# The last two attention tiles transposed into score banks, two expert inputs ahead of the last mixing, and the gate weights transposed two steps earlier

## The edit

Three things change.

- The transposes of tiles 62 and 63 write into `S[0]` and `S[3]` instead of `T[0]` and `T[1]`, and no longer wait for the moves of tiles 60 and 61.
- `EARLY` goes from 1 to 2. With the loop's condition `0 <= t - TILES - LAG + EARLY < EARLY`, `expert_in(0)` is issued at `t = 66`, right behind the transposes of tiles 62 and 63 and ahead of the burst of mixing steps at `t = 67`, and `expert_in(1)` at `t = 67`, behind that burst. Before, `expert_in(0)` was issued at `t = 67` and `expert_in(1)` behind the last mixing.
- `weightsT(0)`, the transpose of the first half's gate weights into `S[3]`, is issued ahead of step 5 of the last mixing instead of ahead of step 7.

```diff
-BY = dict(spread=4, weightsT0=7, divide=1, ...
+BY = dict(spread=4, weightsT0=5, divide=1, ...
...
-EARLY = 1
+EARLY = 2
...
+        def probsT_bank(t):
+
+            return T[t % NTB] if t < TILES - 2 else (S[0] if t % 2 == 0 else S[3])
+
...
                 V.tensor_copy(probsT[:, g % 2, :, at:at + QT],
-                              T[t % NTB][:, :].rearrange("p (n i) -> p n i", i=QT)).then_inc(s_tv, 1)
+                              probsT_bank(t)[:, :].rearrange("p (n i) -> p n i", i=QT)).then_inc(s_tv, 1)
...
-                A.activation(probsT[:, g % 2, :, at:at + QT], T[t % NTB][:, :].rearrange("p (n i) -> p n i", i=QT),
+                A.activation(probsT[:, g % 2, :, at:at + QT], probsT_bank(t)[:, :].rearrange("p (n i) -> p n i", i=QT),
                              ACT.Copy).then_inc(s_ta, 1)
...
             def transpose_probs(t):
                 pe.wait_ge(s_e, t + 1)
-                if t >= NTB:
+                if t >= NTB and t < TILES - 2:
                     act = on_act(t - NTB)
                     pe.wait_ge(s_ta if act else s_tv, moved(t - NTB, act))
                 if t == 1:
                     pe.wait_ge(s_kf, 1)
-                transpose_tokens(T[t % NTB], probs[:, t % NE, :].rearrange("p (j n) -> p j n", j=NT), NT) \
+                transpose_tokens(probsT_bank(t), probs[:, t % NE, :].rearrange("p (j n) -> p j n", j=NT), NT) \
                     .then_inc(s_et, 1)
```

More of the change, by code:

```diff
@@ L72 @@
           logits=58, logit_max=59, gate_exp=60, gate=61, single=51)
-BY = dict(spread=4, weightsT0=7, divide=1, project=2, norms=2, rstd1=3, rstd2=5, normedT=8, normedT_out=8, low=8,
+BY = dict(spread=4, weightsT0=5, divide=1, project=2, norms=2, rstd1=3, rstd2=5, normedT=8, normedT_out=8, low=8,
           logits=9, logit_max=8, gate_exp=9, gate=9, weightsT=17,
```

## The program it belongs to

```python
# attention, 16 heads of 8, with relative positions
h = layernorm(x)
Q, K, V = split_heads(h @ Wq.T + bq), split_heads(h @ Wk.T + bk), split_heads(h @ Wv.T + bv)
scores = (einsum('bhid,bhjd->bhij', Q, K) + einsum('bhid,ijd->bhij', Q, rel_emb)) / sqrt(8)
attn = softmax(scores)
a = merge_heads(einsum('bhij,bhjd->bhid', attn, V)) @ Wo.T + bo
x = x + layernorm(a)
# 32 experts of width 64, 4 of them kept for each token, and one shared expert of width 128
h = layernorm(x)
gate = softmax(h @ gw + gb)           # 4 of 8 groups kept by their two best, then the 4 best experts
y = sum_e weight[:, e] * ((silu(h @ w1[e] + b1[e]) * (h @ w3[e] + b3[e])) @ w2[e] + b2[e])
y = y + (silu(h @ sw1 + sb1) * (h @ sw3 + sb3)) @ sw2 + sb2
x = x + layernorm(y)
```

## Baseline

| | |
|---|---|
| median of 3 executions | 154.75 us (154.59 to 173.98) |
| the profiled execution's own time | 154.62 us |
| its span, slowest core; all cores | 152.9 us; 151.8 to 152.9 us |
| TensorE matmul busy | 142.8 us (93%) |
| VectorE busy | 117.2 us (77%) |
| ScalarE busy | 98.3 us (64%) |
| GpSimd busy | 63.9 us (42%) |
| chain that ended last, share of TensorE | 60% |

### One profiled run, no edit

The page is one execution under the profiler, slowest core; times in us unless marked ns, Lnnn a source line. Parts: engine busy times, 40 slices in busy tenths (PEclk is TensorE's granted clock), DMA queues, the critical chain, the costliest instruction groups (busy, mean ns, idle before and its releaser), DMA issues.

```text
span 152.9 us, 4545 instructions; the slowest of 8 cores (151.8 to 152.9 us)
## 1 busy us (share of the span) xinstructions
PE 142.8 (93%) x1762; PEld 112.4 (74%) x1762; DVE 117.2 (77%) x316; ACT 98.3 (64%) x246; POOL 63.9 (42%) x88
## 2 busy tenths in 40 slices
PE   5999899999999999999999999699999999999970
PEld 4876365766567877878767677588999799999960
DVE  2778899787975877775899896747996897797663
ACT  3348699777677877855989979715579535333310
POOL 6289489799999995399011000020110000010001
PEclk9999999999999999999999999999999999999995
DMA  3001123004599006600000000000000000001001
GB/s 90 16 10 50 56 84 93 11 0 152 137 194 280 4 11 153 136 0 4 2 4 0 0 4 2 4 4 0 0 4 2 0 0 6 0 0 39 0 0 34
DMA packets 7039, 6.07 MB, mean 40 GB/s; under 512 B 739, under 2 KB 6378, under 8 KB 7018
## 3 DMA queue, kind: packets, MB, share of 16 engines
q1 hardware_dynamic: 6640, 5.64, 14.4%
q10 hardware_dynamic: 378, 0.14, 0.4%
HBM read 5.01 MB, written 0.77 MB: 38 GB/s over the span
## 4 chain that ended last, share of the span: by engine, by line
PE 60%; issue 15%; ACT 12%; DVE 6%; POOL 4%; POOLq 1%; DVEq 0%; ACTq 0%
PE T L1121 11%; PE O L1282 10%; ACT probs L1012 8%; PE S L1255 7%; PE S L1246 6%; PE T L1359 4%; PE S L1329 3%; PE S L1331 2%; PE S L1330 2%; POOL qp L514 2%; PE T L1137 2%; DVE neg_max L730 2%; PE Y L1130 1%; PE Y L1214 1%; ACT probsT L1020 1%
## 5 line engine op out<-in xcount | busy, mean ns | idle before, releaser
L730 DVE TENSOR_REDUCE neg_max<-S 128x1 f32<-128x512 f32 x64 | 41.0, 684 | 12.5 <-PE S L1255 11.9
L1012 ACT ACTIVATE probs<-S,neg_max 128x512 f32<-128x512 f32 x64 | 43.6, 693 | 2.8 <-DVE neg_max L730 2.7
L1121 PE MATMUL T<-ident,probs 128*128 128x128 f32 x256 | 33.6, 273 | 1.3 <-ACT probsT L1020 1.3
L1121 PEld LDWEIGHTS T<-ident,probs 128*128 128x128 f32 x256 | 28.6, 141 | 2.5 <-ACT probs L1012 1.5
L1020 ACT ACTIVATE probsT<-T 128x512 f32<-128x512 f32 x35 | 20.8, 605 | 13.9 <-PE T L1121 13.7
L485 POOL TENSOR_TENSOR stats<-stats,mhalf 128x2 f32<-128x2 f32 (+1 forms) x7 | 5.2, 746 | 57.8 <-DVE stats L619 57.8
L1075 ACT ACTIVATE act<-S,late_cols 128x256 f32<-128x256 f32 x30 | 14.3, 475 | 16.9 <-PE S L1331 16.0
L1246 PE MATMUL S<-k_stack,qc 96*32 96x512 f16 (+11 forms) x320 | 20.1, 340 | 1.0 <-ACT k_stack L1003 0.4
L737 DVE COPY probsT<-T 128x512 f32<-128x512 f32 x29 | 19.8, 681 | 0.9 <-PE T L1121 0.9
L1255 PE MATMUL S<-toep,qp 128*128 128x264 f16 (+23 forms) x128 | 18.5, 267 | 0.0
L864 DVE SCALAR_TENSOR_TENSOR h_sb<-S,late_cols,act 128x256 f32<-128x256 f32 x30 | 14.5, 484 | 5.2 <-PE O L1359 3.8
(11 more groups left out here) (214 smaller groups left out, 221.4 us busy)
## 6 DMA issues: line engine op xcount, KB each, us to landing
toep<-embedding_lines_dram SPq DMA_DIRECT2D x2, 192.0 KB
k_stack<-splits_dram SPq DMA_DIRECT2D x3, 128.0 KB, 2.5
q_stack<-splits_dram SPq DMA_DIRECT2D x3, 96.0 KB, 2.2
x_in<-in_L_attn_x SPq DMA_DIRECT2D x1, 256.0 KB, 3.4
splits_dram<-h_sb SPq DMA_DIRECT2D x1, 256.0 KB, 2.1
out_dram<-xn SPq DMA_DIRECT2D x2, 128.0 KB, 1.8
splits_dram<-act SPq DMA_DIRECT2D x1, 192.0 KB, 2.6
w<-in_L_ffn_sw SPq DMA_DIRECT2D x2, 64.0 KB, 2.6
```

The source lines that it names most:

```text
L730: V.tensor_reduce(neg_max[:, t:t + 1], S[t % NS][:, :], AX, ALU.max, negate=True).then_inc(s_m, 1)
L1012: A.activation(probs[:, t % NE, :], S[t % NS][:, :], ACT.Exp, bias=neg_max[:, t:t + 1], accum_out=sums[:, t:t + 1]).then_inc(s_e, 1)
L1121: last = pe.transpose(bank[:, t * P:(t + 1) * P], src[:, t, :], ident[:, :])
```

## On the chip

Change in run time: -0.51%.

The changed kernel takes 153.85 us, median of 12 executions (153.31 to 154.16), against 154.63 us before (12 executions here). The ratio is 0.9949, with a 95% interval of 0.9939 to 0.9960: 0.8 us less. The forecast was 153.8 us. Ratios and their intervals are worked out from the fast executions of both kernels, so they need not be the quotient of the medians shown.

What follows compares the result with a forecast made beforehand. TensorE was taken to set the pace, except for 1.30 us idle waiting for a bank. A gain of 1.1 to 1.2 us less 0.25 us gave about 0.9 to 1.0 us: 153.8 us, range 153.3 to 154.6.

Steps and rivals of the forecast that it cites:

- gross gain: Transposes of tiles 62 and 63: with banks of their own they end 1.1 us earlier; 1.1 to 1.2 us in the sum.
- that second wait: Before tile 63's transposes: they run from 96.1 us, after its exponential is complete, to about 96.7 us.
- the sum of 0.9 to 1.0 us: Whole kernel: 1.1 to 1.2 us gained at the transposes less 0.25 us lost at the second half's projection.
- The price of the second early expert input: Second half's projection: TensorE arrives near 104.4 us, the division ends near 104.6, so 0.2 to 0.3 us become a new wait.
- a fixed chain: From the last mixing to the division: unchanged in length, so the division's end moves from 105.35 us to near 104.6.
- The gate weights at step 5: Last mixing: gate weights complete a little before 101.25 us, their transpose falls at about 101.8, no stall expected.
- The strongest way to the other side: Last mixing: gate weights late for step 5, TensorE waits 1.5 us, second half's normalization and gate shift; 155.3 us.
- Carried to the end: Behind the projection: TensorE stays full, 17.95 of 18.00 us at full clock, so the gain reaches the end.

## Afterwards

### Why the prediction was right, and where its sizes were off

**The main cause.** The kernel became 0.8 us faster (154.63 to 153.85 us, ratio 0.9949) because the transposes of attention tiles 62 and 63 no longer wait until ScalarE has moved tile 60 out of the bank that they write. Before, TensorE stood idle there for 1.30 us on the slowest core, and 1.29 or 1.30 us on all eight. With only this part put back to the old banks, the rest of the change kept, the wait was there again with 1.29 us and the kernel took 155.05 us against 154.79 us for the kernel before on the same chip. With this part alone, the wait was gone, and the ratio to the kernel before was 0.9924 (0.9894 to 0.9954). Counted on each core from the start of the transposes of tiles 60 and 61, the span ended 58.52 us later in the kernel before (median of the eight cores), 57.78 us in the changed kernel, 57.54 us with the new banks alone and 58.75 us with all but the new banks.

Three lines of the changed kernel's chain of work that ended last (start, duration, engine and what it writes) show the new order: ScalarE's end of tile 62's exponential, 0.04 us, the transposes.

```profile
95.42 0.20 ACT probs L1016
95.63 0.04 issue
95.67 0.66 PE S L1125 x4
```

The Trainium skill, "Perfetto Trace Analysis", section "Matmuls", advises to rotate independent groups of matmuls through different PSUM banks, so that emptying one overlaps the next group. This case agrees at the one place where the rotation of two banks was too short: two more banks took 0.99 us out.

**The size of the gross gain: too high.** The prediction let tile 63's transposes end 1.1 us earlier and put 1.1 to 1.2 us into its sum. They end 0.99 us earlier, 2.48 us behind the start of the transposes of tiles 60 and 61 where it was 3.47 us. Of the 1.30 us of idle time, about 0.05 us stay before tile 62, and 0.25 us turn into a wait for the exponential of tile 63, between the two groups of four transposes. The prediction saw that second wait, but let the four transposes behind it end at 96.7 us; on the time scale of the kernel before (each distance from tile 60 added to 94.34 us, where the slowest core stood then) they ended at 96.82 us (94.34 + 2.48). That is the term that was mis-sized, and it is why the sum of 0.9 to 1.0 us came out above the 0.78 us measured. That the forecast of 153.8 us lies within 0.05 us of the measured 153.85 us is in part luck: it was taken from a median of 154.75 us for the kernel before, which came out at 154.63 us over 12 executions, and the lower start made up for most of the smaller gain.

**The price of the second early expert input: right in size, but the chain behind it was not fixed.** The prediction expected 0.2 to 0.3 us to turn into a new wait before the second half's projection, because one expert input less stands between the last mixing and it while ScalarE's copy and VectorE's division run. Between the end of the last mixing and the projection lay 1.47 us of TensorE's time before, and 1.04 us after. The expert input that went away is 0.66 us long (six matmuls, 0.11 us apart), so without a wait it would be 0.81 us: the loss is about 0.22 us. The trace shows it as 0.33 us of idle time on the weight load, and the remaining 0.11 us is the pace of one matmul, which is no loss. With one early input again, and all else as changed, the projection started 0.22 us sooner. The forecast times of both sides, 104.6 us for the division and 104.4 us for TensorE's arrival, were each some 0.2 us early on the scale of the kernel before, and the error cancelled in their difference, which is luck again.

The prediction also held that the division follows the last mixing by a fixed chain. From the end of the mixing to the end of the division lay 1.18 us before and 0.97 us after, on the slowest core of each. Before, ScalarE was still copying the transposed gate weights when the mixing ended at 104.17 us, and took the attention output (`xnT`) behind these copies:

```profile
103.53 0.64 PE L1282 MATMUL O<-probsT,v_pad 128*32 128x128 f32 x16
...
104.04 0.38 ACT L1067 ACTIVATE cwT<-S 32x256 f32<-32x256 f32 x1
...
104.44 0.39 ACT L1027 ACTIVATE xnT<-O 128x256 f32<-128x256 f32 x1
```

After, those copies were done by 103.37 us, and ScalarE began at 104.08 us, 0.07 us behind the mixing. With only the gate weights' transpose put back ahead of step 7, the chain was 1.17 us long again. So the earlier transpose of the gate weights shortens this chain by about 0.2 us.

**The gate weights at step 5: right.** The prediction expected no stall there, and there is none: they are ready at 100.43 us and wanted at 102.14 us. The prediction had them come a little earlier than before; counted from tile 60 they came 0.99 us earlier (5.92 against 6.91 us), which left more room. The strongest way to the other side, a wait of 1.5 us inside the mixing, did not come about. Put back to step 7 with two early inputs, TensorE waited 0.38 us for the spread weights and the span ended 0.28 us later; with one early input and the new banks the step made no difference (57.54 against 57.56 us from tile 60 to the end). So this part of the change repairs what the second early input would have broken, and brings nothing where there is only one.

**Carried to the end: right.** The projection starts 0.76 us earlier and the span ends 0.74 us earlier, counted from tile 60. From the projection to the end the medians of the two kernels differ by no more than 0.02 us.

So 0.99 us were gained by the banks, 0.22 us given back by the second early input, and 0.77 us remain at the projection by this sum. The best of the kernels measured by this distance is the one with the banks alone or with one early input, 0.22 to 0.24 us ahead of the full change. The device times cannot separate these two from the full change, since the intervals of their ratios overlap or touch its own; that part rests on the eight cores of each trace.

### What to carry to other kernels

When a matmul engine waits for a buffer and not for data, look at the end of a phase for banks whose last user has just finished: there they can be borrowed without cost. Before moving independent work ahead of a phase, see what it covers where it stands: behind the last mixing the expert input hid part of a chain of ScalarE and VectorE of about 1 us, and ahead of it there was no wait left for it to hide. And where the differences are a few tenths of a microsecond and the cores start unevenly, measure from a common event within the kernel, core by core.

### What was not expected

- The cores reach tile 60 at times that differ by 1.1 us within one run of the changed kernel (93.38 to 94.51 us) and by more in another (93.50 to 95.75 us with one early input), but from there on they agree within 0.02 us for the next 10 us and within about 0.2 us at the end of the span. So most of the spread of the cores' spans comes from the part before, and no run here looked into it.
- Instructions of one engine follow each other more closely than their durations say. In the kernel with the gate weights' transpose back ahead of step 7, VectorE's `h_sb` starts at 104.15 and lasts 0.48 us, and the division starts at 104.58; ScalarE's copy starts at 104.09 and lasts 0.39 us, and the next one starts at 104.37. A chain added up from durations is therefore a little too long.
- The table load of ScalarE ahead of its first `Silu` takes 1.28 us (97.28 to 98.56 us) in the changed kernel, and the function starts at 98.57. The early expert input has been ready since 97.65, so ScalarE is late by 0.9 us, but no wait of TensorE follows from it.
